# A graph layer and a 16-expert feed-forward layer on one core: statistics beside the product, padding laid down beforehand, late weights cut in halves

### Which function is being tuned?

```python
def layernorm(x): return (x - mean(x)) / sqrt(var(x) + 1e-5)

deg = maximum((adj != 0).sum(-1), 1)                  # x: 4096 x 256, adj: 4096 x 4096, float32
h = layernorm(x)
pooled = (adj + I) @ h / deg + h                      # rows scaled by 1/sqrt(deg) on both sides
x = x + relu(pooled @ W + b)                          # W: 256 x 256
f = layernorm(x)
probs = softmax(f @ Wr + br)                          # 16 experts
w, idx = top_k(probs, 2); w = w / sum(w)
y = sum over the two chosen experts e of w[e] * (gelu(f @ W1[e] + b1[e]) @ W2[e] + b2[e])
return x + (f + y)                                    # W1: 256 x 512, W2: 512 x 256 each
```

### Which lines change?

x arrives in pieces of 2, 6, 8, 8 and 8 tiles and is transposed as it is. W is centred once, by the product of a constant matrix with it; the scale rstd is applied where y's high part is written. Ten constant products run on TensorE first. y has three banks instead of two. Adjacency's first tile is asked for after most of GpSimd's constants. A pad block is written at the start of the first eight rooms early on; the pads after the counts are issued by GpSimd (ten) and ScalarE (six), and SyncE's first four block loads no longer wait for them. Half of the bias table and the first late weights are asked for in the last tiles. A late weight's low part is cut in two halves, one in each block.

```diff
+GROUPS = ((0, 2), (2, 5), (5, 8)) + tuple((n, n + 4) for n in range(8, 32, 4))
+LEAD = 6
-PADS = ((0, 4), (4, 8), (8, 16))
+PADS = ((0, 10), (10, 16))
+PIECES = (0, 2, 8, 16, 24, 32)
+WARM_UP = 10
-    ps_Y = (banks[6], banks[7])
+    ps_Y = (banks[6], banks[7], banks[3])
...
     def late(q, r):
-        return (U * q + r) // 2 if isinstance(q, int) and r % 2 and U * q + r < 4 * (E - EARLY) else None
+        return (U * q + r) // 2 if isinstance(q, int) and U * q + r < 4 * (E - EARLY) else None
...
+        sp.dma_start(wg_arrival, gnn_W.rearrange("(c p) n -> p c n", p=P)).then_inc(ev("w_gnn_in"), 16)
         for b in QUEUE[0]:
             load_x(sp, 0, b)
-        sp.dma_start(wg_arrival, gnn_W.rearrange("(c p) n -> p c n", p=P)).then_inc(ev("w_gnn_in"), 16)
...
+            if isinstance(t, int) and T - 2 <= t < T:
+                load_b1(t - T + 2)
...
+                after(sp, "pad_made", 0)
+                sp.dma_start(rows[0:U * ROOM, :].rearrange("(e r) w -> r e w", r=ROOM)[0:P, :, :],
+                             pad[:, :].unsqueeze(1).broadcast_to([P, U, RW])).then_inc(ev("first_pads"), 16)
...
+            if isinstance(t, int) and t == T - 1:
+                load_late(0)
+                load_late(1)
...
-        load_late(0)
-        load_late(1)
-        write_pads(sp, 0)
         for odd in (0, 1):
             sp.wait_ge(listed[odd], 16 * TOPK * T // 2)
         sp.wait_ge(ev("multiplied"), T * CH)
-        after_pads(sp, 0)
         for r in range(AHEAD):
             load_block(0, r)
+        load_b1(2)
+        load_b1(3)
...
+        def warm_up():
+            after(pe, "one_dth", 0)
+            for _ in range(WARM_UP):
+                pe.matmul(ps_mean[:, 0:P], one_dth, one_dth, start=True, stop=True)
+        def column_means():
+            pe.wait_ge(ev("w_gnn_in"), 16)
+            for c in range(DC):
+                mm = pe.matmul(ps_mean[:, 0:D], one_dth, wg_arrival[:, c, :], start=c == 0, stop=c == DC - 1)
+            mm.then_inc(ev("w_means"), 1)
         def x_T(n):
-            after(pe, "x_normed", n)
+            after_x(pe, n)
...
-                mm = pe.transpose(ps_xT[n % 2][:, c * P:(c + 1) * P], xn[:, n % XR, c * P:(c + 1) * P], id32[:, :])
+                mm = pe.transpose(ps_xT[n % 2][:, c * P:(c + 1) * P], xin[:, n, c * P:(c + 1) * P], id32[:, :])
...
-            if n >= 2:
-                after(pe, "y_low", n - 2)
+            if n >= 3:
+                after(pe, "y_low", n - 3)
...
         def high_y(n):
+            for g, (first, _) in enumerate(GROUPS):
+                if n == first:
+                    after(act, "rstd_made", g)
             after(act, "y_made", n)
-            act.activation(yh[:, n, 0:D], ps_Y[n % 2][:, 0:D], ACT.Copy, scale=SY).then_inc(ev("y_high"), 1)
+            act.activation(yh[:, n, 0:D], ps_Y[n % 3][:, 0:D], ACT.Identity, scale=rstd[:, n:n + 1]).then_inc(ev("y_high"), 1)
...
+        for odd in (0, 1):
+            act.wait_ge(listed[odd], 16 * TOPK * T // 2)
         write_pads(act, 1)
-        write_pads(act, 2)
...
+        for n in range(LEAD):
+            stats_up_to(n)
+        for n in range(T):
+            low_y(n)
+            if n + LEAD < T:
+                stats_up_to(n + LEAD)
+            if n in (XT // 2, XT + 2, 2 * XT + 2, 3 * XT + 2):
+                if n < XT:
+                    add_own(0, 0)
+                transpose_chunk(0, 0, n // XT)
...
-        def cut_low_late(j):
-            after(V, "w_high", 2 * EARLY + j)
-            n = DC * H
+        def cut_low_late(j, half):
+            if half == 0:
+                after(V, "w_high", 2 * EARLY + j)
+            n = DC * H // 2
...
-        for b in range(Q):
-            load_adj(L, 0, 0, b)
         L.memset(ones16[:, :], 1.0).then_inc(ev("p_ones16"), 1)
...
+        for b in range(Q):
+            load_adj(L, 0, 0, b)
+        L.wait_ge(ev("constants"), 5 + Q)
...
+        for g in range(len(GROUPS)):
+            rstd0(g)
+            if g in (2, 4, 6):
+                for b in range(Q):
+                    load_adj(L, 0, g // 2, b)
...
         over_tiles(L, step)
 
+        write_pads(L, 0)
```

More of the change, by code:

```diff
@@ L98, in build @@
     xin = wall[:, EARLY * WE:EARLY * WE + 2 * T * D].bitcast(F32).rearrange("p (n d) -> p n d", d=D)
[L99 to L100 removed]
+    xT = wall[:, 0:4 * D].bitcast(F32).rearrange("p (n d) -> p n d", d=D)
+    one_dth = wall[:, 4 * D:4 * D + 2 * P].bitcast(F32)
     yparts = wall[:, EARLY * WE + 2 * T * D:].rearrange("p (n w) -> p n w", w=HW + D)
@@ L150, in build @@
     xf_twice = [xf[:, k, :].unsqueeze(1).broadcast_to([P, TOPK, D]) for k in range(2)]
-    mean = sb("mean", [P, T], F32)
     rstd = sb("rstd", [P, T], F32)
[L153 to L157, removed]
+    st6 = sb("st6", [P, T, 6], F32)
+    var = sb("var", [P, T], F32)
+    dif = sb("dif", [P, T], F32)
     pooled = sb("pooled", [P, D], F32)
@@ L164, in build @@
     pad_at = sb("pad_at", [1, E], I32)
+    pad_least = sb("pad_least", [1, E], F32)
     warm = sb("warm", [P, 1], F32)
@@ L203, in build @@
     ps_xT = (banks[4], banks[1])
-    ps_Y = (banks[6], banks[7])
+    ps_Y = (banks[6], banks[7], banks[3])
+    ps_mean = banks[5]
     q_x = [b[:, :].bitcast(F16) for b in banks[0:2]]
@@ L225, in passed @@
         eng.sem_inc(ev("passed"), 1)
-    CONSTANTS = 14
+    CONSTANTS = 16
     base_out = [sem(f"base_out{k}") for k in range(2)]
-    x_in = [sem(f"x_in{c}") for c in range(XC)]
+    x_in = [sem(f"x_in{c}") for c in range(len(PIECES) - 1)]
     a_in = [sem(f"a_in{k}") for k in range(AB)]
@@ L257, in load_x, with after_x @@
     def load_x(eng, c, b):
-        eng.dma_start(xin[b * PQ:(b + 1) * PQ, c * XT:(c + 1) * XT, :].rearrange("p (n h) d -> p n (h d)", h=2),
-                      x_v[b][:, c * XT // 2:(c + 1) * XT // 2, :]).then_inc(x_in[c], 16)
+        first, end = PIECES[c], PIECES[c + 1]
+        eng.dma_start(xin[b * PQ:(b + 1) * PQ, first:end, :].rearrange("p (n h) d -> p n (h d)", h=2),
+                      x_v[b][:, first // 2:end // 2, :]).then_inc(x_in[c], 16)
+    def after_x(eng, n):
+        if n in PIECES:
+            eng.wait_ge(x_in[PIECES.index(n)], 16 * Q)
     consts = [(wr[:, :, :], Wr.rearrange("(c p) n -> p c n", p=P)),
@@ L286, in over_tiles, with asked_at, cut_at @@
             step(T // RUN - 1, k)
+    def asked_at(i):
+        return (0, 1) if isinstance(i, int) and i == T // RUN - 1 else (0, 2)
+    def cut_at(i):
+        return (1, 2) if isinstance(i, int) and i == T // RUN - 1 else (1, 3)
     def is_(t, cond):
@@ L347, in _ @@
     def _(sp):
+        sp.dma_start(wg_arrival, gnn_W.rearrange("(c p) n -> p c n", p=P)).then_inc(ev("w_gnn_in"), 16)
         for b in QUEUE[0]:
             load_x(sp, 0, b)
-        sp.dma_start(wg_arrival, gnn_W.rearrange("(c p) n -> p c n", p=P)).then_inc(ev("w_gnn_in"), 16)
         for b in QUEUE[0]:
             load_x(sp, 1, b)
+        for b in QUEUE[0]:
+            load_x(sp, 2, b)
         for dst, src in consts:
             sp.dma_start(dst, src).then_inc(ev("consts_in"), 16)
-        for c in (2, 3):
-            for b in QUEUE[0] + QUEUE[1]:
+        for c in (3, 4):
+            for b in (0, 2, 1, 3):
                 load_x(sp, c, b)
@@ L362, in store_base, with load_late, load_b1 @@
               .then_inc(base_out[k % 2], 16)
-        def load_b1():
-            sp.wait_ge(ev("at_made"), T * CH)
-            b1_v = b1.rearrange("(c e) h -> c (e h)", c=CH).unsqueeze(1)
+        def load_late(j):
+            sp.wait_ge(ev("w_cut"), 2 * EARLY + (j - 1 if j >= 2 else 0))
+            sp.dma_start(staged(j % 2, j % 2), w_dram(EARLY + j // 2, j % 2)).then_inc(w_late[j % 2], 16)
+        b1_v = b1.rearrange("(c e) h -> c (e h)", c=CH).unsqueeze(1)
+        def load_b1(c):
+            sp.wait_ge(ev("at_made"), (T - AB + c + 1) * CH)
             n = E * H // CH
-            for c in range(CH):
-                sp.dma_start(b1all[:, c * n:(c + 1) * n], b1_v[c].broadcast_to([P, n])).then_inc(ev("b1_in"), 16)
+            sp.dma_start(b1all[:, c * n:(c + 1) * n], b1_v[c].broadcast_to([P, n])).then_inc(ev("b1_in"), 16)
         def step(i, k):
@@ L380, in step @@
                 sp.dma_start(b2hl[E:2 * E, :], b2l).then_inc(ev("b2_in"), 16)
-            if k % 2 == 0 and is_(t, lambda t: t < T):
-                which = k // 2
+                after(sp, "pad_made", 0)
+                sp.dma_start(rows[0:U * ROOM, :].rearrange("(e r) w -> r e w", r=ROOM)[0:P, :, :],
+                             pad[:, :].unsqueeze(1).broadcast_to([P, U, RW])).then_inc(ev("first_pads"), 16)
+            if k in asked_at(i):
+                which = asked_at(i).index(k)
                 if is_(i, lambda i: i >= 1):
@@ L414, in bstep @@
                 sp.wait_ge(ev("spare_pads"), 16)
-                after_pads(sp, 2)
+                for which in range(len(PADS)):
+                    after_pads(sp, which)
             if exists(*nxt):
                 load_block(*nxt)
-        load_late(0)
-        load_late(1)
```

(149 more changed lines are left out.)

17 lines of the change are left out of this document (2 added, 15 removed).

### What did one profiled run look like?

One profiled execution on the slowest core, in us unless ns is written; L12 is line 12 of the kernel. 1 busy time (PEld: TensorE's weight loads), 2 busy tenths in 40 slices (PEclk: granted clock), 3 DMA queues, 4 the chain that ended last, 5 costly groups with the idle time before them and its releaser, 6 DMA issues.

```text
span 646.1 us, 17010 instructions
## 1 busy us (share of the span) xinstructions
PE 585.0 (91%) x4732; PEld 459.4 (71%) x4733; DVE 456.3 (71%) x1433; ACT 248.7 (38%) x515; POOL 307.2 (48%) x348
## 2 busy tenths in 40 slices
PE   1998999999999999999717999899999999999993
PEld 1687888888888888888604666566666777777772
DVE  2664899999999999999733766667755565555662
ACT  2786343444344443444312344343332323233331
POOL 7213366666666666663320333544534443444443
PEclk9999999999999999999957999999999999999998
DMA  8916899999999999995593545666544443434320
GB/s 232 226 26 108 165 196 211 217 205 214 207 212 198 222 210 208 209 218 141 195 337 97 129 112 122 142 143 137 119 72 70 82 82 61 78 62 79 63 51 1
DMA packets 67450, 94.60 MB, mean 146 GB/s; under 512 B 9232, under 2 KB 42288, under 8 KB 66896
## 3 DMA queue, kind: packets, MB, share of 16 engines
q0 software_dynamic: 32928, 51.03, 45.6%
q1 hardware_dynamic: 32176, 40.32, 21.2%
q10 hardware_dynamic: 2304, 2.72, 1.3%
HBM read 103.71 MB, written 25.83 MB: 201 GB/s over the span
## 4 chain that ended last, share of the span: by engine, by line
PE 32%; DMA 5%; issue 5%; DVE 4%; ACT 2%; SPq 1%; POOLq 1%; DVEq 1%; POOL 0%
PE bank L584 13%; PE bank L607 11%; PE bank L592 4%; DMA out_dram<-orows,at_xg 4%; PE bank L562 2%; DVE hgs L1143 1%; ACT xseT L775 1%; PE bank L601 1%; DVE feat L1132 1%; DMA rows<-pad 1%; DMA at_xg<-rows 1%; DVE orows L1157 1%; DVE hl L1149 1%; SPq L336 0%; DVEq L1137 0%
## 5 line engine op out<-in xcount | busy, mean ns | idle before, releaser
L480 PE MATMUL bank<-wall,at_xg 128*128 128x257 f16 x1024 | 238.7, 273 | 1.9 <-DVE at_xg L842 1.6
L482 PE MATMUL bank<-wall,at_xg 128*128 128x256 f16 x1024 | 233.4, 273 | 0.0
L1322 POOL DMA_INDIRECT out_dram<-orows,at_xg x79 | 128.1, 1621 | 182.3 <-DMA out_dram<-orows,at_xg 101.2
L584 PE MATMUL bank<-wall,feat 128*128 (+1 forms) x474 | 118.0, 386 | 11.1 <-issue 8.3
L769 ACT ACTIVATE hgs<-hgs 128x512 f32<-128x512 f32 x79 | 49.8, 630 | 201.2 <-DVE hgs L1143 201.2
L1149 DVE SCALAR_TENSOR_TENSOR hl<-bank,xseT 128x512 f16<-128x512 f32 x79 | 54.6, 692 | 92.1 <-ACT xseT L775 92.1
L480 PEld LDWEIGHTS bank<-wall,at_xg 128*128 128x128 f16 x1024 | 102.9, 100 | 18.4 <-DVE at_xg L842 5.0
L1291 POOL DMA_INDIRECT rows<-feat,posi x64 | 72.7, 1136 | 85.4 <-issue 82.7
L482 PEld LDWEIGHTS bank<-wall,at_xg 128*128 128x128 f16 x1024 | 100.3, 98 | 15.3
L607 PE MATMUL bank<-wall,xseT 128*128 (+1 forms) x632 | 108.2, 273 | 0.0
L842 DVE STREAM_TRANSPOSE at_xg<-abuf 128x512 int32<-128x512 int32 x128 | 87.0, 698 | 3.9
(11 more groups left out here) (148 smaller groups left out, 768.1 us busy)
## 6 DMA issues: line engine op xcount, KB each, us to landing
abuf<-in_adj_dram POOLq DMA_DIRECT2D x128, 256.0 KB, 6.5
wst<-in_L_ffn_W_dram SPq DMA_DIRECT2D x32, 512.0 KB, 7.4
at_xg<-rows SPq DMA_DIRECT2D x79, 136.0 KB, 2.1
out_dram<-orows SPq DMA_DIRECT2D x32, 128.0 KB
abuf<-in_L_ffn_b_dram SPq DMA_DIRECT2D x4, 1024.0 KB, 9.8
wall<-in_x_dram SPq DMA_DIRECT2D x12, 256.0 KB, 13.4
rows<-pad ACTq DMA_DIRECT2D x12, 136.0 KB, 3.2
out_dram<-orows,at_xg POOLq DMA_INDIRECT x79, 3.9
```

What stands on the lines that cost most here:

```text
L480: both = [lambda: pe.matmul(ps_acc[odd][:, 0:D + 1], w, yh[:, j, 0:D + 1], start=j == 0, stop=j == T - 1), lambda: pe.matmul(ps_acc[odd][: ...
L482: lambda: pe.matmul(ps_acc[odd][:, 0:D], w, yl[:, j, :], start=False, stop=False)]
L584: mm = pe.matmul(q_h[r % 2][:, :], a, w, start=n == 0, stop=n == 3 * DC - 1)
L1322: L.indirect_dma_start(out, bass.IndirectOffsetOnAxis(ap=info[r][:, 0:1].bitcast(U32), axis=0), orow[r], None, bounds_check=N - 1, oob_is_ ...
```

### What were the times without the change?

| what | value |
|---|---|
| median of three runs (range) | 645.96 us (645.86 to 646.65) |
| the profiled execution's own time | 647.67 us |
| its span in the profile | 646.1 us |
| busy in it: TensorE, VectorE, ScalarE, GpSimd | 585.0, 456.3, 248.7, 307.2 us |
| TensorE busy from 60 to 280 us, DMA share there | 218.07 of 220 us, 0.99 |
| TensorE busy from 317.5 to 340 us, granted clock there | 3.95 of 22.5 us, 0.57 |
| one cut of late weights on VectorE (at 351.50 us) | 1.23 us |

### What happened to the run time?

Change in run time: -1.6%.

| | before | after |
|---|---|---|
| median of four runs (range) | 646.31 us (645.86 to 646.71) | 636.13 us (633.52 to 637.54) |
| ratio, 95% interval | | 0.9837 (0.9813 to 0.9861) |
| the profiled execution: its own time, its span | 647.67, 646.1 us | 633.52, 632.0 us |
| counts out on VectorE | 326.5 us | 318.4 us |
| from the counts to the first expert's transposes | 14.0 us | 7.05 us |

The kernel became about 10 us faster (1.6%). The profiled execution is the fastest of the four after the change; the two spans differ by 14.1 us, so the rows show some 4 us more than the median gained.

The account below looks back on a forecast made before the run. TensorE was taken to bound the stretches around all three changed places, so time is won only where it idles or runs slowly. 645.96 - 5 - 6.5 - 4 = 630.5 us, for overlaps 631; eight times in ten 623 to 640 us.

Parts of the forecast that it names:

- Start: First stage: unnormalized x is transposed early, and the first neighbour product moves from 24 to about 19 us: 5 us gained.
- adjacency's first tile lands at 18 to 20, the first neighbour product moves from 24 to about 19: First stage: adjacency's first tile, asked for some 7 us later and sharing DMA engines with x, still allows 5 us gained.
- The fourth product: First stage: the fourth product x·W, at 20.73 us before, waits for GpSimd's first rstd and starts near 14 us.
- three products run before any rstd is needed: First stage: with x transposed unnormalized, three products x·W run on TensorE before any needs rstd; no separate size given.
- The ten constant products: Opening of TensorE: they end the slow opening earlier, where a tile takes about 1.9 us against 1.3 later.
- Seam: From counts to first expert's transposes: first blocks wait only for the token listing, not pads; transposes at 334, 6.5 us gained.
- Late weights: Hidden product of the experts: its 8.3 us in 21 waits, beside low-part cuts of 1.23 us, about halve: 4 us gained.
- Halved cuts in every block should leave about half: Experts' blocks: low-part cuts split over every block leave about half of the hidden product's 8.3 us of waits.
- The way to end slower: Graph stage: adjacency's first tile lands late, successors slide, TensorE waits, pads hold up additions: 650 us; slower by over 0.2%: 0.05.

### Why was the prediction right in its sum and where it missed?

Forecast were 631 us (623 to 640) by three gains: 5 us at the start, 6.5 us at the seam, 4 us in the late weights. Measured were 636.13 us, from 646.31: inside the range, but 5 us less gain than the likeliest case. Of the three gains two came in their size and one did not come at all.

**The main cause** of the gain is twofold. TensorE starts on unnormalized x at about 6 instead of 13.6 us, which brings the counts behind the graph stage forward by 8.1 us in the profiled execution and by 4.7 to 7.8 us in four other kernels profiled with the same start. And the seam from the counts to the first expert's transposes is 7.05 instead of 14.0 us. The seam's share is shown by runs that put its two parts back; no run put the old start back, so its share rests on the traces.

**Start, forecast 5 us: right in size, for partly other reasons.** The step "adjacency's first tile lands at 18 to 20, the first neighbour product moves from 24 to about 19" held: 19.44 us. The fourth product, forecast near 14, came at 13.27. The step "three products run before any rstd is needed" missed by one: ScalarE's first high part, which needs rstd, stands ahead of the third tile's copy, so the third product waited already and started at 12.09, and the fourth followed 1.2 us behind. Not in the sum were 3.3 us between the first neighbour product and the last transpose of x (35.2 us before, 31.9 after): TensorE's waits there for normalized x (1.3 us) and for a free bank (0.4 us) are gone, and the rest lay in smaller pauses. Not in it either was the price of the wait for adjacency itself. TensorE stood 3 us in the profiled execution and 4.4 and 5.05 us in two other profiled kernels with this start; in both of these the granted clock read 0.66 from 20 to 25 us and the counts came at 321.6 and 321.8 instead of 318.4 us. This fits the spread of 633.5 to 637.5 us, and why the fastest of the four runs, the one profiled, shows more than the median. With adjacency asked for first the time was 633.54 us (632.7 to 635.1); the intervals of the two ratios, 0.9767 to 0.9815 and 0.9813 to 0.9861, just overlap. That the clock makes the whole of these 2.6 us was not tested by itself.

**The ten constant products, forecast to end the slow opening: they do, but no gain from that is shown.** Without them the product of the means took 2.04 instead of 1.03 us, yet the third and fourth product x·W started at 12.07 and 13.26 us, against 12.09 and 13.27 with them, because they wait for GpSimd's first rstd in either case. The whole took 639.69 us, 3.6 us more (ratio 0.9868 against 0.9837; the intervals overlap). In the profiled execution the clock was at half from 20 to 25 us, where it read 0.66 in three other kernels with this start, and the counts came 0.6 and 0.8 us later than in two of these; but 3.4 us more than in the changed kernel lay in the first 32 blocks (127.6 us), where TensorE waited for blocks of tokens.

**Seam, forecast 6.5 us: right in size, half of its reason missing.** The prediction took all of it from the wait for pads and had no term for the loads that were moved. With the old pads alone put back, the seam took 10.7 us and the kernel 639.41 us: the wait is worth 3.7 us, since pads now land in 2.6 instead of 5.63 us. With the old order of the bias and late weight loads alone put back, it took 11.05 us and the kernel 639.32 us: 4.0 us, as the DMA share from 316 to 320 us is 1.0 instead of 0.25 and the last scatter of tokens takes 5.49 us to land. The two add to 7.7 us where the seam gained 6.95, so they overlap a little. So some 3.0 of the pads' 5.63 us before the change had come with those loads beside them.

**Late weights, forecast 4 us: wrong, this is the step that failed.** "Halved cuts in every block should leave about half" of 8.3 us of waits. They left 9.3 us, and the first 32 blocks took 124.3 instead of 123.5 us. With the cuts whole again the kernel took 636.04 us, the same. Two things in the step were wrong.

First, the 8.3 us were put down to the cuts because they stood beside them. But none of these waits lies in the first eight blocks, which have four of the 16 cuts, and 3.2 us of them lie in the last 46 blocks, which have no cut of late weights; the trace names nothing that TensorE waited for in them. The waits that do name the cuts' engine in the first eight blocks, for VectorE's copy and low part, were 1.9 us before and 1.3 after. What the 8.3 us are stays open; they were gone in a kernel in which both parts of a weight had one address (last section).

Second, a shorter cut was expected to hold TensorE up less in all. But VectorE and ScalarE form a ring that is gone round once a block: copy 0.34, bias 0.61, GELU 0.63, high part 0.49, low part 0.69, weighing 0.41, together 3.17 us; TensorE needs 3.38 us a block. A whole cut lifts every second block to 4.13 us, a half cut lifts every block to 3.80: 7.52 or 7.60 us for two, where TensorE alone would need 6.76. A half cut of 0.68 us is longer than the 0.2 us of slack, so halving moved the delay and did not hide it. With almost no cut the first eight blocks took 27.0 instead of 30.05 us, so the cuts do cost 3 us there. What they cost over all 32 blocks no run shows cleanly: that kernel won 4.4 us over them, but it also lost its "issue" waits there and waited 6.6 us for blocks of tokens.

**The way to end slower**, adjacency sliding through the middle, did not occur: from 60 to 280 us TensorE was busy 219.6 of 220 us at a DMA share of 1.02. The Trainium skill says, in "DMA: Bandwidth & Descriptors", Queues, rings and completion order, that each DMA engine goes round robin between the queues that have work; the runs agree as far as they show it: with adjacency asked for first, SyncE's two requests of x's second piece took 7.4 us to land (median), and 5.5 us with adjacency asked for later.

### What carries over to other kernels?

Before taking a wait for the price of some work, look whether it also occurs in stretches that have none of that work. Splitting a piece of work helps only if the split piece fits in the slack of the step it is put in: add up the ring of engines around one step first, and compare it with the busiest engine's own time. When a small transfer takes long to land on the path, look at what large loads are in flight beside it, for a later or earlier request of those may be worth as much as taking the small one away. And an earlier start that ends in a wait can lose part of its gain in the slow clock behind that wait.

### What did the runs show of the hardware that was not expected?

- The same code starts in two ways. TensorE stood for adjacency's first tile 3.0 and 3.3 us in two profiled kernels, and the granted clock stayed at full speed; it stood 4.4 and 5.05 us in two others, and the clock read 0.66 from 20 to 25 us, with a product x·W up to 1.91 instead of 1.03 us. In the kernel with 16-column cuts a wait of 3.2 us was enough for 0.66, and with adjacency asked for first a wait of 2.8 us for x was followed by 0.71, so the length of that one wait does not decide alone.
- x's second piece and adjacency's first tile trade places, while the DMA share reads 1.0 to 1.2. With adjacency asked for later, TensorE waited 0.4 to 1.6 us for x's second piece in three profiled kernels, and VectorE transposed adjacency's first tile at 18.7 to 19.0 us; in the three others with that order there was no wait for x, and it came at 20.1 to 20.6 us.
- Computing addresses may cost TensorE time. In the experts' rounds where the expert is read from a table, using one address for both parts of a weight took the register operations for the hidden products from 4 to 2 a block (56 in 14 blocks, 30 in 15), and 46 blocks without any cut went from 159.5 to 153.5 us, 0.13 us a block. That run changed the data read as well, so the addresses are the likely cause and not one shown in isolation.
